# Mask fetched through ScalarE's DMA queue, first steps in a fixed order, timetable recomputed

**Trace summary.** One profiled execution on the slowest core, in us unless ns is written; L12 is line 12 of the kernel. 1 busy time (PEld: TensorE's weight loads), 2 busy tenths in 40 slices (PEclk: granted clock), 3 DMA queues, 4 the chain that ended last, 5 costly groups with the idle time before them and its releaser, 6 DMA issues. The chain is left out here.

```text
span 1036.7 us, 30330 instructions; the slowest of 8 cores (1028.4 to 1036.7 us)
## 1 busy us (share of the span) xinstructions
PE 920.9 (89%) x10011; PEld 607.6 (59%) x10011; DVE 825.5 (80%) x3344; ACT 752.6 (73%) x1526; POOL 645.6 (62%) x1102
## 2 busy tenths in 40 slices
PE   5757887988789999899889999898999999999998
PEld 2536776767646666565555666666556665554444
DVE  5457798899989888987887888998888987677551
ACT  1325585767788878798777888777887888967764
POOL 2696756567676567665755767675665665467432
PEclk9768998889899999999899999999999999999999
DMA  8100000000012101111011111110120012113221
GB/s 178 19 1 9 10 6 5 6 10 6 5 38 73 41 11 37 41 42 41 9 38 37 46 38 45 42 32 16 42 71 20 24 33 68 40 38 107 70 74 41
DMA packets 30854, 39.12 MB, mean 38 GB/s; under 512 B 7336, under 2 KB 30082, under 8 KB 30436
## 3 DMA queue, kind: packets, MB, share of 16 engines
q1 hardware_dynamic: 30700, 37.19, 13.5%
HBM read 33.49 MB, written 3.69 MB: 36 GB/s over the span
## 5 line engine op out<-in xcount | busy, mean ns | idle before, releaser
L1817 ACT ACTIVATE ht<-ps,packed 128x392 f32<-128x392 f32 x512 | 268.2, 591 | 38.6 <-PE ps L1099 28.1
L1109 PE MATMUL ps<-ht,we 128*64 128x392 f32 x1024 | 195.8, 506 | 2.6 <-ACT ht L1817 0.8
L1099 PE MATMUL ps<-xs,we_hi 128*128 128x392 f16 x512 | 170.1, 332 | 3.7 <-DVE tt L1337 1.3
L1099 PE MATMUL ps<-xs,we_lo 128*128 128x392 f16 x512 | 169.1, 330 | 0.0
L1565 POOL TENSOR_TENSOR sc<-sc,mx 113x392 f32<-113x392 f32 x128 | 109.1, 869 | 49.9 <-DVE mx L1285 49.4
L1464 DVE SCALAR_TENSOR_TENSOR yg<-ps,packed,gb 128x392 f32<-128x392 f32 x128 | 77.4, 618 | 42.9 <-PE ps L1109 29.8
L1109 PEld LDWEIGHTS ps<-ht,we 128*64 128x64 f32 x1024 | 64.1, 136 | 77.4 <-issue 61.2
L1537 POOL TENSOR_TENSOR rs<-ve,cs 98x4 f32<-98x4 f32 x96 | 99.4, 1035 | 14.0 <-DVE z L1256 1.1
L1654 ACT ACT_TABLE_LOAD x72 | 92.4, 1283 | 11.0 <-DMA packed<-in_wts 8.3
L1099 PEld LDWEIGHTS ps<-xs,we_hi 128*128 128x128 f16 x512 | 51.0, 100 | 55.6 <-ACT ht L1817 13.5
L952 PE MATMUL ps<-cs,pr 113*98 113x113 f32 x512 | 71.5, 285 | 11.0 <-DVE sc L1280 4.4
(11 more groups left out here) (205 smaller groups left out, 2262.9 us busy)
## 6 DMA issues: line engine op xcount, KB each, us to landing
gb<-gates SPq DMA_DIRECT2D x128, 196.0 KB, 3.7
out_y<-yo SPq DMA_DIRECT2D x32, 98.0 KB
xg<-in_x SPq DMA_DIRECT2D x29, 98.0 KB
bias<-in_rel SPq DMA_DIRECT2D x1, 1200.5 KB, 12.8
bias<-in_w SPq DMA_DIRECT2D x2, 512.0 KB
packed<-in_wts SPq DMA_DIRECT2D x1, 871.5 KB, 7.0
gb<-in_amask SPq DMA_DIRECT2D x2, 300.1 KB
we<-in_w SPq DMA_DIRECT2D x1, 512.0 KB
```

Source lines behind the costliest of these rows:

```text
L1099: last = pe.matmul(bank(f"in{b}", g)[:, 0:GTOK], we1[half][:, 128 * b:128 * (b + 1)], xs[:, g.j % 2, :], start=(half == 0), stop=(half == 1))
L1109: last = pe.matmul(bank(f"out{p}", g)[C * e:C * (e + 1), 0:GTOK], we2[:, b, :], ht[:, b % 8, :], start=(h == 0), stop=(h == 1), skip_group ...
L1817: act.activation(ht[:, b % 8, :], bank(f"in{b}", g)[:, 0:GTOK], ACT.Gelu, bias=be1[:, b:b + 1], scale=1.0 / WSCALE).then_inc(S["h_ready"], 1)
```

**Old kernel.**

| | before |
|---|---|
| median of 3 runs | 1045.55 us (1041.68 to 1110.63) |
| the profiled execution's own time | 1038.48 us |
| its span on the slowest core | 1036.7 us (all cores 1028.4 to 1036.7) |
| granted clock of TensorE, mean by core | 0.954 to 0.964 |
| busy: TensorE, VectorE, ScalarE, GpSimd | 89%, 80%, 73%, 62% of the span |

**Computes.**

```python
x = _L0_conv_ref(x, ...)                 # window attention, 7x7 windows, 8 heads, then an MLP
    # attn = (q * scale) @ k.T + transpose(rpb_table[rel_index])   position bias by head
    # attn = softmax(attn + attn_mask[window]) ; out = attn @ v ; proj ; x = x + out
    # x = x + fc2(LN(gelu(fc1(LN(x)))))
t = t + _L1_attn_ref(_ln_t(t), ...)      # linear attention over all 3136 positions of one image
    # kv = sum over positions of k.T @ v ; out = gelu(proj(q @ kv + bias)) + bias
t = t + _L1_ffn_ref(_ln_t(t), ...)       # 8 experts, the two best of each token, by gate
```

**Patch.** The two mask transfers move from SyncE's queue, where they came last of the setup, to ScalarE's queue, where they are ScalarE's first instructions. All hours of TIMETABLE are new, and with them the order of the steps on every engine and the PSUM banks. In the setup the order becomes: TensorE `hot csum eoff` (before `csum hot eoff`); VectorE `sua st1 suc su2 su3`, so the comparison rows `su2` come before the folding of the weights `su3`, which was ahead; ScalarE `zh pos1 w1hi` (before `w1hi zh pos1`); GpSimd has `zl` of group 0 before `w1lo` (before: after it), and `bi0 bi1` of group 0 after `zl/2` instead of after `zl/3 keB/1`. The extra products of AWAKE are placed anew (`k` of group 0 has 13 instead of 6, the 17 before `G` of group 6 are gone, the 17 before `comb` of group 31 stay).

```diff
 TIMETABLE = """
-    csum: 1604
-    hot: 1916
-    eoff: 2714
-    zT: 3146 3608 3884 4565 9425 10550 12073 ...
+    hot: 1961
+    csum: 2759
+    eoff: 2860
+    zT: 3160 4130 4505 4997 9982 11559 12224 ...
...
-    comb: 29283 29931 32289 34770 38364 40511 43034 ... 95274 96426
...
 AWAKE = """
-    G: 6x17
     comb: 31x17
-    fc10: 4x3 9x4
-    fc2: 1x2 4x4 5x4 8x4
-    k: 0x6 1x6 5x6 6x6
+    fc10: 1x4 5x3
+    fc2: 1x4 4x4 6x4 8x4
+    hT0: 4x2
+    k: 0x13 1x6 5x6 12x6
...
-            sp.wait_ge(cleared, 1)
-            for w in range(2):
-                sp.dma_start(mask_sb[w * C:w * C + WA, 0:TILES * WA].rearrange("q (p k) -> q p k", k=WA),
-                             amask.rearrange("(p w) q k -> w q p k", w=2)[w]).then_inc(mask_in, 16)
...
         def _(act):
+            act.wait_ge(cleared, 1)
+            for w in range(2):
+                act.dma_start(mask_sb[w * C:w * C + WA, 0:TILES * WA].rearrange("q (p k) -> q p k", k=WA),
+                             amask.rearrange("(p w) q k -> w q p k", w=2)[w]).then_inc(mask_in, 16)
             act.wait_ge(weights_in, 32)
             act.wait_ge(cleared, 4)
```

More of the change, by code:

```diff
@@ L114 @@
[L114 to L125, removed]
@@ new lines @@
+    v: 3765 4329 4815 6982 10288 11758 12461 13715 15976 18056 19166 20748 22998 25810 31808 34423 35619 38816 42461
+        44734 47874 49210 51671 54307 57143 60101 62423 64582 67804 71662 74548 75323
+    s0: 3944 4425 6559 7409 10367 11960 13006 15649 16473 18425 19650 22042 23498 29775 32593 34595 35843 38477 41248
+        44051 48116 49583 51750 54962 57798 59505 62679 65185 67244 71389 74713 75592
+    s1: 4048 5116 6852 7692 10447 12142 13498 15749 16771 18977 19772 22122 24046 30349 32946 34695 37041 40022 41806
+        44986 48297 50337 51966 55042 58280 60019 62858 65265 68568 72461 75181 76581
@@ new lines @@
+    pT0: 6186 7142 8417 10110 11343 13340 15256 17707 18336 20031 22204 23726 28374 31188 34531 36537 39794 42685
+        45673 48379 50672 51830 54614 57272 60202 62502 65059 68212 70814 74792 76762 78372
+    pT1: 6268 7185 8713 10152 11386 13457 15299 17788 18505 20094 22259 24183 28416 31747 34944 36849 40159 42765
+        45886 48720 50797 52619 54684 57315 60244 62545 65102 68255 70857 74835 76817 78414
+    o0: 6354 7302 8674 10239 11472 13902 15538 17917 18876 20160 22506 25480 29952 32718 34675 36726 39982 42848 45866
+        48552 50845 52088 55760 57607 60433 63079 66266 68948 72363 74964 76960 78619
@@ new lines @@
+    pT2: 6392 7322 8790 10528 11426 13672 15418 17829 18545 20274 22414 25344 29910 32434 34985 36889 40200 42806
+        45926 48761 50865 52660 54871 57462 60353 62615 65142 68466 71044 74876 76873 78531
+    pT3: 6473 7364 8871 10590 11492 14106 15460 17872 18790 20444 22570 25765 30109 32673 35027 36932 40242 42868
+        45969 48804 50908 52702 54914 57505 60706 62813 65401 68725 71087 74919 76915 78573
+    o1: 6711 7489 8957 10636 11837 13922 15558 17937 18916 20338 22526 25722 30065 32770 35112 36977 40408 43042 46038
+        49012 50989 52933 55780 57627 60610 63099 66286 69014 72692 75138 76981 78894
@@ new lines @@
+    o2: 6750 7510 8977 10657 11858 13942 15579 17958 18954 20403 22547 25742 30086 32790 35133 37018 40428 43063 46058
+        49060 51010 52954 55801 57670 60751 63120 66307 69146 73333 75158 77001 78914
+    o3: 6794 7533 9042 10718 12246 14246 15917 18026 19090 20635 22698 25893 30237 32813 35156 37250 40470 43086 46208
+        49179 51036 52977 55824 57693 60843 63143 66330 69169 73822 75561 77244 79610
+    oT: 6934 7644 9164 10837 12540 14496 16056 18137 19331 20966 23306 26052 30580 33172 35303 37446 40621 43197 46358
+        49290 51374 53097 56000 57946 61116 63255 66441 69441 73954 75687 77362 79733
@@ new lines @@
+    onT: 7104 7814 9357 11007 13086 15218 16950 18588 19730 21248 23631 27204 30794 33635 35923 37734 41017 43410
+        46564 49975 52048 53487 56655 58242 61464 63505 66869 70182 74168 76178 78334 80267
+    proj: 7227 7937 9594 11129 13212 15343 17095 18715 19896 21525 23899 27878 30916 33991 36108 38104 41327 43627
+        46782 50140 52215 53859 56895 58545 61594 63925 66991 70364 74290 76361 78456 80391
+    z2T: 8204 9395 11881 12944 14544 16250 18214 20426 21172 23577 24708 29854 32235 35072 37715 40451 42728 45068
+        48098 51356 53590 55253 58932 60874 63642 66361 69072 71741 75542 77275 79554 81325
@@ new lines @@
+    fc10: 8499 9502 12040 13580 14651 16386 18379 20548 21286 23769 24935 29973 32341 35205 37872 40575 42913 45265
+        48204 51495 53814 55465 59056 61164 63833 66489 69395 71925 75735 77444 79688 81621
+    fc11: 8586 9547 12086 13625 14696 16624 18626 20919 21479 23852 25298 30018 32387 35251 37918 40669 42959 45331
+        48250 51595 53934 55511 59102 61210 63878 66535 69489 72117 75927 77490 79802 81667
+    hT0: 9000 9669 12329 14155 14795 16908 18673 21035 21600 24780 25387 30268 32844 35509 38061 40935 43738 45553
+        48639 51917 54433 55609 59217 61422 64000 66640 69539 72075 75994 77637 79848 81765
@@ new lines @@
+    hT1: 9073 9711 12602 14197 14843 17249 19379 21208 21642 24860 25440 30310 32886 35551 38199 40977 43780 45595
+        48681 52141 54476 55720 59449 61757 64225 67204 69632 72422 76216 77684 79996 81814
+    fc2: 9212 9837 12728 14331 14969 17432 19505 21334 21768 25022 25577 30436 33028 35698 38332 41103 43906 45721
+        48849 52290 54725 55855 59585 61883 64367 67330 69812 72547 76436 77908 80122 81940
+    uT: 10680 12696 14476 15729 16733 19145 20899 22333 24026 27538 28237 31787 34366 37281 40002 42140 45310 47444
+        50086 53433 56260 56875 61560 63485 65943 68918 71642 73562 78053 79968 81601 83040
@@ new lines @@
+    kv: 10786 12873 14583 15836 16858 19252 21122 22456 24133 27784 29724 32290 34891 37772 40109 42266 46081 47605
+        50216 53540 56446 57222 61669 63592 66139 69200 71970 73669 78274 80305 81714 83288
+    G: 12642 14276 16104 17040 18232 19970 22359 23203 24605 28760 31134 33438 36445 39070 41751 43245 48453 49367
+        51541 55124 57553 58985 62759 65346 67984 72021 72727 75083 78805 80911 83859 84030
+    mixp0: 23398 43389 65483 84142
+    mixp1: 23479 43471 65576 84219
+    mixp2: 23669 43548 65724 84382
@@ new lines @@
+    mixp3: 23816 43702 65907 84498
+    lp: 24224 24305 24344 25500 25538 25953 35383 38238 43856 44695 45634 50419 53008 56496 57994 61719 66189 66228
+        68508 72383 73582 74365 77723 81854 84791 84829 84868 84906 84945 84983 85022 85060
+    xnT: 25992 26878 27518 28815 32926 35421 38178 40915 46018 47483 49040 52748 56426 58912 61256 64806 67784 68994
+        71905 74206 75974 77606 79782 83268 85824 86720 87009 88121 88469 89565 90416 91868
+    logit: 26100 27242 28006 30628 35187 37531 39161 42746 46317 48994 50779 54415 56535 59430 61502 65004 67894 69127
+        72164 74628 76663 78639 81142 83703 86094 87174 87316 88686 89998 91417 92823 94099
@@ new lines @@
+    comb: 29323 30154 32476 34780 39330 40500 43117 46242 49083 52858 55178 57723 60631 63174 65630 68650 71132 72781
+        74984 79297 81344 83338 84716 86789 88612 89491 90803 92109 93061 94337 95628 96770
+    sua: 810
+    st1: 916 2271 2363 2455 7791 8521 10469 11837 13926 15759 17521 19123 20535 22138 24342 28470 31361 34406 36534
+        38585 41761 44037 47195 50552 53000 54289 57303 58967 62002 64676 67399 70865
+    suc: 967
+    su2: 1558
+    su3: 1938
+    mv1: 2322 2414 2603 2827 7854 8584 11237 11937 13988 16574 17958 19344 20598 22539 24404 28679 31456 34511 36597
+        38688 41824 44425 47258 50615 53062 54352 57366 59030 62064 64739 67504 70928
@@ new lines @@
+    z: 2678 3082 4135 4402 9377 11148 11740 13061 15200 16954 18485 20073 22351 23158 24947 29366 32039 35134 36999
+        39047 42590 44881 48002 51295 53473 56346 58315 60504 63602 66038 69027 71776
+    wcen: 2878
+    eb: 3181
+    keA: 3874 4355 5125 6771 10291 11890 12936 15579 16321 18063 19533 21972 23395 24141 30343 32994 35534 38298 41045
+        43680 45862 48898 50804 53737 55799 58790 61115 63794 66934 70713 74642 75420
+    ve: 3921 6870 7617 9311 11295 12574 14544 16651 18110 19813 20855 23096 25969 30390 32907 35657 37442 40536 43153
+        46386 49499 51385 53091 56435 57741 60981 63197 66544 69229 73871 75611 77293
@@ new lines @@
+    sb0: 4698 6116 7103 8406 10520 12072 13223 15810 17380 18574 20025 22189 23726 29874 32719 34695 36088 38746 41644
+        44229 48309 49683 51850 55080 57898 59847 62779 65300 67975 71594 74812 76803
+    sb1: 4746 6164 7150 8453 10568 12120 13270 15858 17427 18622 20362 22567 23793 29981 32766 34790 36135 38793 41692
+        44348 48357 49730 51897 55127 58007 59894 62848 65347 68022 71696 74860 76956
+    mx0: 4793 6211 7198 8613 10615 12167 13318 15905 17474 18669 20409 22674 23840 30028 32814 34838 36441 38900 41955
+        44546 48690 49866 52024 55317 58219 60255 62895 65802 68189 71866 74907 77051
@@ new lines @@
```

(143 more changed lines are left out.)

541 lines of the change are left out of this document (180 added, 361 removed).

**Predicted.** TensorE was taken to bound the kernel from about 120 us on. Setup minus 4 to plus 4 us and steady order minus 6 to plus 6 us, on about 1043 us, gave 1043 us, range 1033 to 1054.

**Effect.** Slower: a run takes 1.5% more time than it did.

| | before | after |
|---|---|---|
| median | 1045.86 us (6 runs) | 1059.95 us (6 runs, 1054.46 to 1061.98) |
| ratio after to before | | 1.0148, 95% interval 1.0123 to 1.0173 |
| the profiled execution's own time, its span | 1038.48, 1036.7 us | 1060.26, 1058.5 us (cores 1043.1 to 1058.5) |
| granted clock by core | 0.954 to 0.964 | 0.938 to 0.954 |

The account below looks back on a forecast made before the run.

Parts of the forecast that it names:

- TensorE bounds the kernel: From about 120 us on TensorE is the limit: busy 221.74 of 240 us between 520 and 760 us, clock 0.99.
- a new order can only move a small part of the 18 us of idle time per 240 us: Steady stretch: permuting steps removes no TensorE work, so it shifts little of the idle time, minus 6 to plus 6 us.
- The mask's queue was not waited for: Setup: the mask's issuing on SyncE's queue ends at 24.2 us, before SyncE has position rows to send; freeing it wins nothing.
- its small rows may delay the weights by some us: Setup: on ScalarE's queue the mask's small rows travel beside the weights and may delay them by some us.
- The position copies come up to 2 us earlier: Setup, ScalarE: the copies no longer wait for the 1.91 us split of the expert weights, up to 2 us earlier.
- group 0's first transposed copy later: Setup, ScalarE: the first transposed copy now stands behind the whole expert scaling, about 7 us.
- the setup's gains and delays cancel: Setup: earlier position copies and group 0's low part (about 4 us) offset the delays; sum minus 4 to plus 4 us.
- VectorE's key expansion of group 1: Stretch from 45 to 80 us: the expansion held 3.52 us beside GpSimd now precedes the bias tiles, minus 3 us at most.
- The way to 1060 us: Strongest way to the other side: mask transfers, expert split and a worse-fitting order add up to a slower kernel, 1060 us.
- 4 us by the mask's transfers: Setup, slower case: the mask's transfers delay the packed weights and rows by 4 us.
- 4 by the expert split: Setup, slower case: the split of the expert weights delays group 0 by another 4 us.
- 8 by an order that fits worse: TensorE, slower case: the new order of steps fits it worse, costing 8 us.

**Why the prediction was wrong.**

The prediction was no measurable change, 1043 us, with 1033 to 1054 as its range; the change costs 1.0148 times the kernel before (1.0123 to 1.0173), about 15 us, and its median is 1059.95 us.

The main cause is the new timetable, in the early and in the late part of the kernel, and not the move of the mask. With the mask alone put back on SyncE's queue the kernel still took 1.0133 times the old time. With only the steps behind 335 us in the new order it took 1.0123, with only those ahead of 335 us 1.0087, and with only those ahead of 235 us 1.0064. These parts add up to more than the whole, so they are not independent. The late part is the order of the steps and the PSUM banks almost alone; in the early part the extra products were placed anew too, and no run parts them from the order or the setup from the groups behind it.

Two forms of the loss are seen. At the first image's turn to its back steps, TensorE waits at other places and then runs at half speed: 27.7 us of half-speed time between 250 and 330 us instead of 14.1. More extra products there (45) brought it down to 20.1 us and the matmuls of that part from 65.0 to 62.2 us, but they took as long as they saved, so no run has won this loss back. At 744 us the new list sends a group's load of x behind all four loads of the gates, and VectorE's first step on the group comes next. On core 1 VectorE waits 3.26 us (1.53 at the same step before) and TensorE 3.22 us (0.34 before). A fifth x buffer, which removes VectorE's waits for x, makes the changed kernel 5.6 us faster, uncertain by about 4, and the old one 3.6 us. So only some 2 us of the change's 15 are shown to go with it, and the intervals do not resolve even these. What the rest of the later steps' cost is made of stays open. Between 490 and 830 us TensorE's waits for `xhl` grow from 2.3 to 7.0 us in the mean of the cores, those for `ht` from 1.9 to 3.6, those for `kvn` from 1.3 to 3.3, and those for `z2t`, under 0.8 us before, are 3.8 us; those for `uhl` fall from 3.5 to 1.2.

Point by point:

- *TensorE bounds the kernel, and a new order can only move a small part of the 18 us of idle time per 240 us: plus or minus 6 us in all.* This step failed. The first half held: TensorE is busy 89% of the span in both. But idle time is no bound on a loss, and not all of what an order costs appears as idle time: in the trace of the change TensorE's waits grew by only 3.5 us, while the same matmuls took 13.7 us longer, because half-speed time rose from 84.7 to 114.7 us. Nor do the waits keep within the 6 us: with only the steps behind 335 us in the new order they grew by 7.4 us and the matmuls by 4.6. The prediction gave the clock of 0.99 in the steady stretch and treated it as fixed, and it gave no price for the removed 17 extra products ahead of `G` of group 6; removing just those from the old kernel costs 3.1 us (1.0030, 1.0013 to 1.0047).
- *The mask's queue was not waited for, so the move wins nothing, and its small rows may delay the weights by some us.* This held, in small: with the mask alone put back the kernel is 1.5 us faster than the change, uncertain by 4. The packed weights land 7.1 us after their issue, 7.2 in the kernel before and 6.8 with the mask alone put back, in the mean of the cores; the index rows take 13.7 to 14.7 us in the runs with the mask on ScalarE's queue and 12.7 to 13.4 in those with it on SyncE's. The Trainium skill, "DMA: Bandwidth & Descriptors", section "Issuing engines are not separate DMA queues", says that transfers of all issuing engines run on the same 16 DMA engines and that issuing from several saves only the sequencer's time. The trace agrees: ScalarE's queue was occupied with the mask until 25.9 us (2.17 + 23.77) where SyncE's had been until 24.2 (10.62 + 13.57), though it was issued 8.45 us earlier.
- *The position copies come up to 2 us earlier, group 0's first transposed copy later, and the setup's gains and delays cancel.* The parts held: the position copies start at 27.8 us in the mean of the cores, at 29.1 before, and ScalarE's first transposed copy at 35.2 us, at 34.7 before. The delay of that copy by the expert weights was over-sized: it was put at about 7 us, but the scaling takes 3.3 us and the split 1.9, 5.2 together. Whether the whole cancels is not settled. Where both kernels have run the same products, the changed one is level at 78 us and 3.5 us behind at 135 us; no run has the setup's new order alone.
- *VectorE's key expansion of group 1, held 3.52 us, now comes ahead of the bias tiles: minus 3 us.* Wrong in the reading and in the sign. The row of 3.52 us is the expansion of group 2; that of group 1 stood ahead of the tiles in the old list already and took 0.57 us. In the changed kernel those of groups 0, 1 and 2 take 2.60, 4.91 and 14.83 us. The Trainium skill, "SBUF — State Buffer", section "Who interferes with whom", says that a VectorE instruction with two SBUF inputs contends with a GpSimd instruction that reads SBUF, and that the order of issue decides which of them blocks the other. The trace agrees: each of these expansions starts while a GpSimd operation is running (at 44.23 us, in GpSimd's subtraction of 43.63 to 44.30) and ends 0.42 us after GpSimd's unbroken series has ended. TensorE, 6.5 us behind at 46 us, is level with the old kernel at 78 us.
- *The way to 1060 us: 4 us by the mask's transfers, 4 by the expert split, 8 by an order that fits worse.* That this sum meets the measured time is luck, as two of its three terms are not there: the mask's is 1.5 us, uncertain by 4, the split's is about 0.5 us at the first transposed copy, and the timetable's is nearly the whole.

**What to carry to other kernels.**

When fixed orders of all engines are replaced, price the new one by the granted clock too: compare the products done, each weighed with its time at the full clock, and not busy time, and look at each place where TensorE waits over 1 us. A timetable's distance between a transfer and its reader needs the measured time from issue to landing, and the queue's own list: here the hours gave 2.66 us in both kernels and the reader started 4.07 us after the issue, which itself stood behind four other loads. Splicing two timetables at one hour, first part new or last part new, finds in a run each where a difference arises, but the parts need not add up.

**What the hardware showed that was not expected.**

- VectorE's `kexp` operation, which mostly takes 0.57 us, lasted 14.83 us (53.72 to 68.54 us) beside 17 GpSimd operations that followed one another without a gap from 53.26 to 68.12 us. It ended 0.42 us after the last of them. The one held 4.91 us also ended 0.42 us after GpSimd's series (48.72 and 49.14 us), and so did the one held 3.52 us in the kernel before (48.37 and 48.79 us). The same 0.42 us stands on all 8 cores.
- Removing 1.9 us of useless products ahead of a place where TensorE waits anyway cost 3.1 us, since the wait, now 3.09 us, was followed by products at half speed (1.11 us for 0.69 us of work).
